# A four-layer transformer kernel: narrow queries and keys projected and split once per sample, then spread over rows by bf16 0/1 products; some weight loads moved into the second block

### What does this kernel compute?

```
HD = D // H = 8                                  # layers 1 and 3
h = modulate(ln(x), shift, scale)
q, k, v = heads(h @ Wq + bq), heads(src @ Wk + bk), heads(src @ Wv + bv)   # src = h or context
sim = einsum('bhid,bhjd->bhij', q, k) * HD ** -0.5
o = einsum('bhij,bhjd->bhid', softmax(sim), v) @ Wo + bo
x = x + gate * o
```

### What was edited?

For a narrow attention, queries (and keys) of a sample are projected once, with compact weights of 128 columns (layer 1's self-attention uses the normalised features without a product), and split once into a high and a low bf16 half. Per pair of groups a "spread" step then multiplies both halves by a 0/1 matrix on 32-row tiles, four bf16 products into two banks, and a "place" step copies both banks into the row form, on ScalarE for queries and on VectorE for keys. One unit of the row form now holds two groups. The scheduler gets other leads for narrow groups and a limit on how many narrow maxima and scores tiles may stand filled and not yet consumed. The compact weights of layers 1 and 3 are loaded by 8-column strips; the loads of the first cross-attention's and the region's weights go from the first block to the second, and the rotary table shares memory with `wide_cross`. The core of the diff:

```diff
-def split_narrow(pl, key, a, s, part, source, weights, G=None, unit=None, hold=(), cross_k=None):
-
-    r = pl.turn("his", 2)
+def split_narrow(pl, a, s, part, source, weights, keys, cross_k=None):
+
+    r = pl.turn("his", HALVES)
     old = pl.his_free[r]
-    if cross_k is None:
-        mm, ah, dl = 858, 590, 670
+    n, mm, ah, dl = (N, 858, 570, 667) if cross_k is None else (NC, 235, 200, 200)
+    if a.name == "L1s":
+        fill, src = None, source
     else:
-        mm, ah, dl = 4 * 235, 4 * 170 if a.biased else 400, 4 * 140 if a.biased else 430
-    fill = pl.add("project", "pe", key, mm, [source, *weights, *hold, old], banks=1, G=G, a=a, s=s)
-    hi = pl.add("hi", "act", key + 0.01, ah, [fill, old], G=G, a=a, s=s)
-    lo = pl.add("lo", "dve", key + 0.02, dl, [hi, fill, *hold], G=G, a=a, s=s)
-    lo.frees = [fill]
+        fill = src = pl.add("project", "pe", keys[0] - 3.0, mm, [source, *weights, *old], banks=1, a=a, s=s)
+    hi = pl.add("hi", "act", keys[0] - 2.0, ah, [src, *old], a=a, s=s)
+    lo = pl.add("lo", "dve", keys[0] - 1.9, dl, [hi, src], a=a, s=s)
     for st in (fill, hi, lo):
-        st.fill, st.hi, st.p, st.cross_k, st.r, st.old = fill, hi, None, cross_k, r, old
-        st.part, st.unit, st.source, st.weights, st.hold = part, unit, source, weights, hold
-    pl.his_free[r] = lo
-    return [lo]
+        if st is not None:
+            st.fill, st.hi, st.p, st.cross_k, st.r, st.old = fill, hi, None, cross_k, r, old
+            st.part, st.source, st.weights = part, source, weights
+    lo.frees = [fill] if fill is not None else []
+    places = []
+    for pair in range(2):
+        hold = tuple(pl.unit_free[pl.units[a.n, s, pair]]) if cross_k is None else tuple(pl.ck_free[cross_k])
+        spread = pl.add("spread", "pe", keys[pair], 2 * n / 2.4 + 10, [lo], mode="row32", banks=2, a=a, s=s, p=pair)
+        on = "act" if part == "q" else "dve"
+        place = pl.add("place" if on == "act" else "place_k", on, keys[pair] + 0.01,
+                       70 + 2 * n * (0.83 if on == "act" else 1.04), [spread, *hold], a=a, s=s)
+        place.frees = [spread]
+        for st in (spread, place):
+            st.fill, st.lo, st.pair, st.cross_k, st.r, st.part, st.hold = spread, lo, pair, cross_k, r, part, hold
+            st.unit = pl.units[a.n, s, pair]
+        places.append(place)
+    pl.his_free[r] = [x.fill for x in places]
+    return lo, places
...
+            if not a.wide:
+                source = pl.hqk[s] if a.name == "L1s" else pl.h[s]
+                keys = [max(T[a.n, s, 2 * pair] - max(10.0, L) - max(L, 9.0), pl.project_key) for pair in range(2)]
+                lo_q, qs = split_narrow(pl, a, s, "q", source, weights, keys)
+                low = [[x] for x in qs]
+                if a.cross:
+                    low = [x + [ck[n]] for n, x in enumerate(low)]
+                else:
+                    lo_k, ks = split_narrow(pl, a, s, "k", source, weights, [k + 0.3 * max(10.0, L) for k in keys])
+                    low = [x + [ks[n]] for n, x in enumerate(low)]
+                pl.project_key = keys[1] + 0.31 * max(10.0, L)
+                if a.name == "L1s":
+                    pl.hqk_free[s % 2] = [lo_q, lo_k]
+                for G in groups:
+                    G.low = low[G.g // 2]
...
-    lead = max(10.0, L) if not (a.cross and a.wide) else 13.0
+    lead = max(10.0, L) if a.wide and not a.cross else 13.0 if a.wide else LEAD_NARROW_CROSS if a.cross else LEAD_NARROW
...
+MOST_WAITING = {"max": 2, "scores": 1}
...
+                    if kind in waiting and st.mode == "row32" and waiting[kind] >= MOST_WAITING[kind]:
+                        continue
...
+LEAD_NARROW = 18.0
+LEAD_NARROW_CROSS = 10.0
...
-                sp.dma_start(wide_cross[:, 0:3072], cross0_in[:, 0:3072]).then_inc(sems["w0cross"], 16)
-                load_out_weights(sp, wide_cross, cross0_in, sems["w0cross"])
-                sp.dma_start(region[:, 0:2 * FF], kept_in[:, KEPT_AT["L0ff1"][0]:KEPT_AT["L0ff1"][0] + 2 * FF])\
-                    .then_inc(sems["region"], 16)
-                first = REGION_AT["pick_qk"][0]
-                sp.dma_start(region[:, first:first + 3 * 512],
-                             kept_in[:, KEPT_AT["pick_qk"][0]:KEPT_AT["pick_qk"][0] + 3 * 512])\
-                    .then_inc(sems["region"], 16)
-                load_small_v(sp, w("L1c_v"), "L1c_v", sems["region"])
-                load_small_out(sp, w("L1s_wo", 0, 256), "L1s_wo", sems["region"])
-                load_small_out(sp, w("L1c_wo", 0, 256), "L1c_wo", sems["region"])
-                first = REGION_AT["L1w1"][0]
-                sp.dma_start(region[:, first:first + 3 * FF],
-                             kept_in[:, KEPT_AT["L1w1"][0]:KEPT_AT["L1w1"][0] + 3 * FF]).then_inc(sems["l1w"], 16)
-                sp.wait_ge(const_loaded, 20 * 16)
+                sp.wait_ge(const_loaded, CONST_PARTS)
...
+                taken, picked = spread_sel[:].rearrange("p w (i c) -> p w i c", c=32), \
+                    spread_pick.rearrange("p (i c) -> p i c", c=32)
+                for which, (lo, hi) in ((0, (8, 24)), (1, (24, 32)), (2, (8, 16)), (2, (24, 32)), (3, (16, 24))):
+                    nc.vector.tensor_copy(taken[:, which, :, lo:hi], picked[:, :, lo:hi]).then_inc(setup_vector, 1)
+                dve.wait_ge(setup_vector, 22)
...
+                sp.dma_start(wide_cross[:, 0:3072], cross0_in[:, 0:3072]).then_inc(sems["w0cross"], 16)
+                load_out_weights(sp, wide_cross, cross0_in, sems["w0cross"])
+                sp.dma_start(region[:, 0:2 * FF], kept_in[:, KEPT_AT["L0ff1"][0]:KEPT_AT["L0ff1"][0] + 2 * FF])\
+                    .then_inc(sems["region"], 16)
+                load_small(sp, w("L1c_v"), "L1c_v", sems["region"])
+                for name in ("L1c_q", "L1c_k", "L3s_q", "L3s_k", "L3c_q", "L3c_k"):
+                    load_small(sp, w(name), name, sems["region"], 8)
+                load_small_out(sp, w("L1s_wo", 0, 256), "L1s_wo", sems["region"])
+                load_small_out(sp, w("L1c_wo", 0, 256), "L1c_wo", sems["region"])
+                first = REGION_AT["L1w1"][0]
+                sp.dma_start(region[:, first:first + 3 * FF],
+                             kept_in[:, KEPT_AT["L1w1"][0]:KEPT_AT["L1w1"][0] + 3 * FF]).then_inc(sems["l1w"], 16)
+                for g in range(GROUPS):
+                    src = vec_in[:, VECS_HELD + 4 * g:VECS_HELD + 4 * g + 4]
+                    sp.dma_start(narrow_bias[32 * g:32 * g + 32, :],
+                                 src.rearrange("(i r) o -> i r o", r=32)[:, 8:16, :]).then_inc(sems["region"], 16)
                 for st in order["sp"]:
...
-                            name = "pick_qk" if a.name == "L1s" else f"{a.name}_{st.part}"
-                            if st.cross_k is None:
-                                last = nc.tensor.matmul(bank(st), w(name, G.g * P), src, start=True, stop=True)
-                            else:
-                                for g in range(GROUPS):
-                                    last = nc.tensor.matmul(bank(st)[:, g * NC:(g + 1) * NC], w(name, g * P), src,
-                                                            start=True, stop=True)
+                            for x in st.old:
+                                if fresh("pe", x):
+                                    pe.wait_ge(*done(x))
+                            last = nc.tensor.matmul(narrow_source(st), w(f"{a.name}_{st.part}"), src,
+                                                    start=True, stop=True)
+                    elif kind == "spread":
+                        if fresh("pe", st.lo):
+                            pe.wait_ge(*done(st.lo))
+                        n = N if st.cross_k is None else NC
+                        first = 0 if st.part == "q" else 2
+                        for low, half in enumerate((his, los)):
+                            for g in range(2):
+                                rows = slice(64 * st.pair + 32 * g, 64 * st.pair + 32 * g + 32)
+                                last = nc.tensor.matmul(banks[:, st.bank + g, 0:n], spread_sel[rows, first + low, :],
+                                                        half[rows, st.r, 0:n], start=low == 0, stop=low == 1)
...
+                        if not a.wide:
+                            given = st.source if st.fill is None else st.fill
+                            if fresh("act", given):
+                                act.wait_ge(*done(given))
+                            bias = narrow_bias_of(st)
+                            last = nc.scalar.activation(his[:, st.r, 0:N if st.cross_k is None else NC], narrow_source(st),
+                                                        ACT.Identity, bias=0.0 if bias is None else bias)
...
+                    elif kind == "place":
+                        for x in st.hold:
+                            if fresh("act", x):
+                                act.wait_ge(*done(x))
```

(108 more changed lines are left out.)

87 lines of the change are left out of this document (35 added, 52 removed).

### What does the profiler show before the change?

The page is one execution under the profiler, slowest core; times in us unless marked ns, Lnnn a source line. Parts: engine busy times, 40 slices in busy tenths (PEclk is TensorE's granted clock), DMA queues, the critical chain, the costliest instruction groups (busy, mean ns, idle before and its releaser), DMA issues.

```text
span 2245.2 us, 34296 instructions
## 1 busy us (share of the span) xinstructions
PE 2104.9 (94%) x14282; PEld 770.4 (34%) x14282; DVE 1419.0 (63%) x1923; ACT 1242.2 (55%) x1588; POOL 645.4 (29%) x365
## 2 busy tenths in 40 slices
PE   4799999999999989889999999999999998889997
PEld 3233333333444322223333333333344442222232
DVE  1977788775867667787564444444434446788762
ACT  1344444444566576777665444444445555677785
POOL 0466677666322000000004444444520000000010
PEclk9899999999999998999999999999999998999998
DMA  7000000000100020000000000000000000000000
GB/s 195 1 1 1 1 1 1 1 1 1 39 1 2 1 54 1 1 1 20 1 1 15 1 1 1 1 1 1 1 1 1 1 1 1 1 1 1 1 6 14
DMA packets 17003, 21.14 MB, mean 9 GB/s; under 512 B 8465, under 2 KB 14033, under 8 KB 16081
## 3 DMA queue, kind: packets, MB, share of 16 engines
q1 hardware_dynamic: 16848, 18.95, 3.1%
HBM read 17.90 MB, written 1.05 MB: 8 GB/s over the span
## 4 chain that ended last, share of the span: by engine, by line
PE 57%; DVE 6%; ACT 6%; issue 2%; POOL 0%; DVEq 0%; ACTq 0%
PE banks L1314 7%; PE banks L1291 7%; PE banks L1273 7%; PE banks L1322 5%; PE banks L1218 4%; DVE neg_max L1586 4%; PE banks L1362 4%; ACT probs L1477 3%; PE banks L1229 3%; PE banks L1344 3%; PE banks L1369 2%; PE banks L1331 2%; PE banks L1206 2%; PE banks L1201 2%; PE banks L1297 2%
## 5 line engine op out<-in xcount | busy, mean ns | idle before, releaser
L1586 DVE TENSOR_REDUCE neg_max<-banks 128x2 f32<-128x1024 f32 (+1 forms) x640 | 712.4, 1133 | 306.1 <-PE banks L1273 304.3
L1477 ACT ACTIVATE probs<-banks 128x1024 f32<-128x1024 f32 (+1 forms) x640 | 641.9, 1023 | 384.9 <-PE banks L1297 302.2
L1676 POOL TENSOR_TENSOR probs<-probs 128x1024 f32<-128x1024 f32 x192 | 462.1, 2433 | 327.8 <-PE banks L1314 275.7
L1273 PE MATMUL banks<-qk 64*128 64x512 bf16 (+1 forms) x2048 | 302.0, 387 | 30.9 <-DVE neg_max L1586 20.0
L1291 PE MATMUL banks<-qk 64*128 64x512 bf16 (+1 forms) x2048 | 304.3, 383 | 24.5 <-DVE neg_max L1586 11.0
L1314 PE MATMUL banks<-probs,vs 128*32 128x512 f32 x2048 | 246.0, 597 | 0.5 <-ACT probs L1477 0.3
L1680 POOL TENSOR_TENSOR heads_out<-heads_out,recip 128x512 f32<-128x512 f32 x32 | 40.6, 1267 | 714.2 <-ACT recip L1495 714.2
L1666 POOL TENSOR_TENSOR rope_buf<-rope_buf 128x512 f32<-128x512 f32 (+1 forms) x104 | 129.7, 1265 | 265.3 <-DVE rope_buf L1538 265.3
L1291 PEld LDWEIGHTS banks<-qk 64*128 64x128 bf16 (+1 forms) x2048 | 85.9, 94 | 295.8 <-issue 116.6
L1273 PEld LDWEIGHTS banks<-qk 64*128 64x128 bf16 (+1 forms) x2048 | 91.3, 94 | 252.9 <-issue 67.0
L1322 PE MATMUL banks<-probs,vs 128*32 128x512 f32 x1024 | 146.0, 645 | 0.0
(11 more groups left out here) (157 smaller groups left out, 2499.2 us busy)
## 6 DMA issues: line engine op xcount, KB each, us to landing
wide_self<-self_in SPq DMA_DIRECT2D x2, 1536.0 KB, 7.8
wide_cross<-cross_in SPq DMA_DIRECT2D x2, 1536.0 KB, 9.6
region<-kept_in SPq DMA_DIRECT2D x3, 768.0 KB, 4.4
probs<-mod_w_in SPq DMA_DIRECT2D x1, 1600.0 KB, 6.3
xs<-x_in SPq DMA_DIRECT2D x4, 256.0 KB, 7.4
wide_self<-self_in SPq DMA_DIRECT2D x16, 64.0 KB, 7.7
wide_cross<-cross_in SPq DMA_DIRECT2D x16, 64.0 KB, 8.4
wide_self<-kept_in SPq DMA_DIRECT2D x1, 1024.0 KB, 4.9
```

The costliest lines, as they stand in the source:

```text
L1273: last = nc.tensor.matmul(to, q_side(G, st.p, ql)[rows, q * P:(q + 1) * P], k_side(G, st.p, kl)[rows, 0:nk], start=n == 0, stop=n == len(t ...
L1477: last = nc.scalar.activation(probs[0:a.nk, st.slot, :, :], banks[0:a.nk, st.fill.bank:st.fill.bank + 2, :], ACT.Exp, scale=a.scale)
L1586: last = nc.vector.tensor_reduce(to, src, AXIS_X, ALU.max, negate=True)
L1676: last = nc.gpsimd.tensor_tensor(so_far, so_far, probs[:, G.probs[st.p, st.t].slot, :, :], ALU.add)
```

### What were the times without the change?

| what | value |
|---|---|
| median of 3 runs | 2242.17 us (2238.53 to 2243.53) |
| the profiled execution's own time | 2247.0 us, span 2245.2 us, granted TensorE clock 0.978 |
| busy in the whole span | PE 2104.9, DVE 1419.0, ACT 1242.2, POOL 645.4 us |
| 820 to 980 us (layer 1, self), busy of 160 us | PE 143.6, DVE 126.6, ACT 113.8 us |
| 1300 to 1500 us (layer 2, wide self), busy of 200 us | PE 199.8, DVE 98.5, ACT 92.5 us |

### What was predicted before the run?

The prediction took TensorE as the first limit of the narrow layers, with VectorE and ScalarE close behind. From 2242 us it took 40 for the narrow layers and 4 for the start: 2198 us, range 2155 to 2232.

### Did it help?

New time over old: 0.9882, so faster.

| | before | after |
|---|---|---|
| median, us | 2242.56 (4 runs) | 2216.76 (4 runs, 2210.1 to 2217.68) |
| span of the profiled execution, us | 2245.2 | 2213.9 |
| granted clock, mean of the span | 0.978 | 0.968 |
| span x granted clock, us | 2195.8 | 2143.1 |
| PE, DVE, ACT busy, us | 2104.9, 1419.0, 1242.2 | 2059.3, 1386.6, 1220.3 |

The ratio is 0.9882, interval 0.9859 to 0.9905: 25.8 us faster by the medians, 44 forecast. The fourth line is a quantity that this document uses: the span that would be left if TensorE had its full clock all the time and the rest went with it. It is an estimate, since waits for other engines don't shrink with TensorE's clock. In it the change saves 52.7 us.

What follows compares the result with a forecast made beforehand.

Steps and rivals of the forecast that it cites:

- The work removed: Narrow attentions: projections and splits dropped, less spreads and placements added, save TensorE some 61 us, VectorE 34 us, ScalarE 17 us.
- TensorE is the first limit: First narrow self-attention, 820 to 980 us: TensorE, busy 90%, limits first; VectorE (79%) and ScalarE (71%) are close behind.
- 40 us saved in the narrow layers: Narrow layers: the three engines work in turn, so about 40 us, between their three savings, come off the time.
- No term for the limit: Narrow layers: the limit on waiting maxima and scores reorders TensorE's queue; it got no us, only width in the range.
- The forecast's way to be slower: Narrow samples: all 16 stall 4 us on project, split, spread and place, 64 us against 44 saved: 2262 us; slower 0.09.
- 4 us at the start: First block: moving the region loads behind it frees about 5 us; new small loads and copies take back 1 to 2.

### Why was the prediction right, and where it missed?

The forecast was 2198 us, 44 us faster, and the kernel came out at 2216.8 us, 25.8 us faster than 2242.6: right in direction and inside the range, with little more than half of the gain. That the direction came out right hung on the new limit, for which the forecast had no term: in this it was lucky. The measured gain has one main cause and one condition. The cause is the work that the new split takes from TensorE, VectorE and ScalarE in the narrow layers (62.9 us of TensorE's alone); no run tells the three engines' shares apart. The condition is the new limit on filled and unconsumed score tiles, without which that gain turns into a loss, because TensorE's granted clock falls. In the profiled spans the 31.3 us gained are the 62.9 us removed, less 17.3 us by which TensorE's other matmul instructions, equal in number, took longer, less 14.3 us more idle time. By stages, 7.6 of the 31.3 us come from the start. Against the old split with the new limit and leads (2236.8 us) the changed kernel is 20 us faster, so beside the start some 12 us are left for the split, an estimate.

- **The work removed.** Forecast: 61 us of TensorE, 34 us of VectorE, 17 us of ScalarE. Measured in the whole span: 45.6, 32.4 and 21.9 us less busy. VectorE was right, and so was the work taken off TensorE: the 80 projections dropped gave back 92.2 us (98 forecast), those of the context 5.4 us (not counted), and the spreads took 34.8 us (36 forecast), 62.9 us net. That TensorE's busy time fell by only 45.6 us comes from its other instructions, which took 17.3 us longer at the lower clock. ScalarE's saving was forecast 5 us too low.
- **TensorE is the first limit.** Right at equal clock. By the medians it looked wrong: with the spreads' products written twice the kernel took 2216.8 us, as without, though TensorE was busy 20.8 us longer. At the same granted clock of 0.968 the span was 20.0 us longer (2233.9 against 2213.9), and multiplied by the clock the spans are 2162 to 2167 us against 2143 to 2151 us over all runs, so the work does count, and the clock hid it. In that one kernel the span went from 2213 to 2234 us as the clock went from 0.979 to 0.968.
- **40 us saved in the narrow layers, with nothing for the clock.** This is the term that was mis-sized. The layers gave back 14.5 us (layer 1) and about 9 us (layer 3) in the profiled spans. The product of span and clock fell from 2195.8 to 2143.1 us, by 52.7, of which 31.3 were left in the span: the clock fell from 0.978 to 0.968 and by this estimate took back 21 us. TensorE was idle 154.6 us where it had been idle 140.3, and ran more of the narrow layers at 1.2 GHz, where a step's eight values products take 1.94 us and not 1.06. The lower clock is no necessary price of the removed work: with the same split and limit but the old leads (how far ahead a narrow group's products are ordered) it was 0.975 to 0.981, as in the kernel before.
- **No term for the limit, only width.** Wrong, and by the largest number here. With the new split and the limit kept but the old leads, the kernel took 2208.2 us; with the limit gone too, 2272.3 us, 30 us slower than the kernel before. The clocks are 0.976 and 0.950 at nearly the same product of span and clock (2158.0 and 2159.1 us). Of the 61.6 us between the two profiled spans, 51.8 are the same matmul instructions taking longer, and 9.8 are more idle time of TensorE. On the kernel before, the limit and the leads alone were worth 6 us. The forecast's way to be slower, stalls of the longer chain, named the right place and the wrong mechanism and size: what happened without the limit was in the main a slower clock, not stalls of the spreads.
- **4 us at the start.** The mechanism was right, the size low: 7.6 us. 4.6 us are the earlier end of the first block. Nearly all of the rest is the first six matmul instructions, which took 5.46 us after 6.31 us of waiting and 2.81 us after 1.43 us (4.63 us after 14.12 us, with the loads put back). The granted clock reads 1.00 in all three, so what makes them slow stays open. With the loads put back the kernel took 2231.6 us, 14.9 more, since the moved loads then hold the sync queue until 53.4 us and not 45.0 (the seven by 8-column strips for 14.9 us of it); of the move's 15.1 us, 7.5 only make good the change's own new loads.

On why the clock falls, the Trainium skill ("TensorE: Matmul & The Clock Gate", section "A second HAM failure mode: psum-queue depth-cycling") says that a kernel which cycles through PSUM banks can pause TensorE so often between groups of matmuls that its clock swings between half and full. These traces agree as far as they go: the only levels seen in short slices are near 0.50 and 1.00 with mixtures of them, and the limit on filled tiles changed the mean from 0.950 to 0.976 at equal work. What stays open is what in the order does it. A slice with TensorE busy 2.74 of 4 us came before one fall, but an added 14 to 21 us of products at the spreads lifted the clock in the limited order (0.978 in five of eight runs) and not in the unlimited one (0.950).

### What carries over to other kernels?

Where three engines take turns and TensorE is busy about 90%, a change of its work or order can also change its granted clock, and that can give back a good part of the gain (here an estimated 21 of 52.7 us). So compare the busy time of the instructions that both kernels share, and span times granted clock, in each profile before judging what a change is worth. Try a change of the work together with a change of the order: here the split with the moved loads and the old order lost 30 us, the new order alone gained 6, and all together gained 26. Busy times of two lines that overlap can't be added: the spreads' lines summed to 45.2 us where the engine was busy 34.8. Many short loads belong behind the block whose end others wait for; here the time for which they held the queue was the price, and not their bytes.

### What did the runs show of the hardware that was not expected?

- The same program gets different clocks from run to run: eight runs of one kernel at 0.968 to 0.979, with spans of 2233.9 to 2213.3 us; the kernel before at 0.976 to 0.983, with 2245 to 2233 us. The time follows the clock almost in proportion.
- Without the limit on filled tiles the granted clock fell from 0.976 to 0.950, and the same 14330 matmul instructions were busy 2102.6 us in place of 2050.8.
- Six matmul instructions behind a pause took 5.46 us (pause of 6.31 us) and 4.63 us (14.12 us), and 2.81 us behind one of 1.43 us, while the granted clock reads 1.00 throughout.
- Seven loads of 64 KB by strips of 8 columns held the sync queue for 14.94 us (13.00 us when issued later), where a load of a plain block of columns behind them held it for 0.42 us. In the kernel before a single such load took 0.43 us to issue and the sixteen row loads behind it 16.79 us; behind the seven they took 8.36 us. So such a time depends on what was issued earlier, and the strips' own price stays open.
- The 256 products of the 64 spreads are busy 34.8 us in the changed kernel, and 57.1 us when each spread's are written twice: a second set right behind the first added 22.4 us, less than the first took. (The lines' 22.7 and 22.5 us overlap.)
